# Second routing of a vision tower: line rows compared one by one against a number per partition, token list ahead of the tiles' experts

### What does this kernel compute?

```python
def _L1_ffn_ref(x, Wr, W1, b1, W2, b2):
    T = B * S                                   # 2048 tokens
    x_flat = x.reshape(T, D)
    gate_logits = x_flat @ Wr
    topw, topi = jax.lax.top_k(gate_logits, TOP_K)          # TOP_K = 2
    topw = jax.nn.softmax(topw, axis=-1)
    combine = jnp.zeros((T, N_EXPERTS), dtype=x.dtype)
    combine = combine.at[jnp.arange(T)[:, None], topi].add(topw)
    h = jax.nn.relu(jnp.einsum('td,edh->eth', x_flat, W1) + b1[:, None, :])
    y = jnp.einsum('eth,ehd->etd', h, W2) + b2[:, None, :]
    out = jnp.einsum('te,etd->td', combine, y)
    return out.reshape(B, S, D)
```

### Which lines change?

`line` holds the line numbers in float32 in place of bfloat16. The 32 groups of `onto_line` are written by 32 `tensor_scalar` instructions (128 x 128 each, the line number being an operand of one number per partition) in place of 4 `tensor_tensor` instructions (128 x 1024 each, both inputs broadcast); TensorE is still released after every 8 groups. The three instructions that finish the slot tiles' experts (`of_tile`, `of_tile_i`) stand behind the three that make `token_i` from the bank, in place of ahead of them.

```diff
-        line16 = sb("line16", [P, 2, NT], BF16)
+        line = sb("line", [P, 2, NT])
...
-                link(nc.vector.scalar_tensor_tensor(line16[:, :, :], column16[:, :, :], -float(P), place[:, :, :],
+                link(nc.vector.scalar_tensor_tensor(line[:, :, :], column16[:, :, :], -float(P), place[:, :, :],
                                                     ALU.mult, ALU.add))
...
-                for c in range(2 * NT // CHUNK):
-                    grid = [P, CHUNK, P]
-                    these = slice(c * CHUNK, (c + 1) * CHUNK)
-                    nc.vector.tensor_tensor(
-                        onto_line[:, these, :],
-                        line16[:, :, :].rearrange("p k t -> p (k t)")[:, these].unsqueeze(2).broadcast_to(grid),
-                        iota16[:, :].unsqueeze(1).broadcast_to(grid), ALU.is_equal).then_inc(on_lines, 1)
+                for n in range(2 * NT):
+                    ins = nc.vector.tensor_scalar(onto_line[:, n, :], iota16[:, :],
+                                                  line[:, n // NT, n % NT:n % NT + 1], None, ALU.is_equal)
+                    if n % CHUNK == CHUNK - 1:
+                        ins.then_inc(on_lines, 1)
...
-                link(nc.vector.tensor_reduce(of_tile[:, :], over, AX.X, ALU.add))
-                link(nc.vector.tensor_scalar(of_tile[:, :], of_tile[:, :], NE1 - 1.0, None, ALU.min))
-                nc.vector.tensor_copy(of_tile_i[:, :], of_tile[:, :]).then_inc(tile_known, 1)
 
                 dve.wait_ge(table8, 1)
                 found = bank[7][:, 0:SLOT_TILES]
                 link(nc.vector.tensor_scalar(table[:, 0, :], found, 0.0, idle_row[:, 0:1], ALU.is_equal, ALU.mult))
                 link(nc.vector.scalar_tensor_tensor(table[:, 1, :], found, -1.0, table[:, 0, :], ALU.add, ALU.add))
                 nc.vector.tensor_copy(token_i[:, :], table[:, 1, :]).then_inc(table_known, 1)
+
+                link(nc.vector.tensor_reduce(of_tile[:, :], over, AX.X, ALU.add))
+                link(nc.vector.tensor_scalar(of_tile[:, :], of_tile[:, :], NE1 - 1.0, None, ALU.min))
+                nc.vector.tensor_copy(of_tile_i[:, :], of_tile[:, :]).then_inc(tile_known, 1)
```

### What did one profiled run look like?

The page is one execution under the profiler, slowest core; times in us unless marked ns, Lnnn a source line. Parts: engine busy times, 40 slices in busy tenths (PEclk is TensorE's granted clock), DMA queues, the critical chain, the costliest instruction groups (busy, mean ns, idle before and its releaser), DMA issues. The chain is left out here.

```text
span 760.7 us, 14554 instructions
## 1 busy us (share of the span) xinstructions
PE 640.1 (84%) x4576; PEld 464.7 (61%) x4576; DVE 418.5 (55%) x1098; ACT 259.4 (34%) x644; POOL 184.6 (24%) x218
## 2 busy tenths in 40 slices
PE   6699998949988999999948316586799999999991
PEld 6589997948864555555524214473377777777771
DVE  0156665147847666565568898687544444444440
ACT  0123333414541111111237785541133434344440
POOL 3012121042223000000004450000334454455422
PEclk9799999558989999999965555555799999999997
DMA  9833221245002000000032153897112322332223
GB/s 290 153 94 96 88 82 22 47 119 75 8 1 33 1 1 0 1 0 1 0 90 67 21 51 56 201 276 233 51 27 49 51 43 47 51 48 42 49 22 99
DMA packets 94520, 51.09 MB, mean 67 GB/s; under 512 B 68117, under 2 KB 86710, under 8 KB 94422
## 3 DMA queue, kind: packets, MB, share of 16 engines
q1 hardware_dynamic: 81058, 36.47, 20.4%
q0 software_dynamic: 10048, 11.51, 8.7%
q10 hardware_dynamic: 3348, 2.28, 1.3%
HBM read 35.52 MB, written 13.31 MB: 64 GB/s over the span
## 5 line engine op out<-in xcount | busy, mean ns | idle before, releaser
L1871 POOL DMA_INDIRECT sums_of<-xn,token_i x39 | 61.8, 1584 | 99.9 <-ACT xn L1849 94.4
L1780 PE MATMUL bank<-weights,big 128*128 x468 | 82.7, 327 | 1.4 <-ACT big L1840 1.4
L1026 DVE SCALAR_TENSOR_TENSOR h<-bank,comb,h 128x192 f32<-128x192 f32 x144 | 50.4, 411 | 56.1 <-PE bank L940 56.1
L1780 PEld LDWEIGHTS bank<-weights,big 128*128 128x128 f32 x468 | 75.1, 190 | 2.2 <-issue 2.2
L927 PE MATMUL bank<-xnT,weights 128*128 128x512 f32 x144 | 69.8, 608 | 0.5 <-PEq L490 0.5
L968 ACT ACTIVATE qks<-bank 128x512 f32<-128x512 f32 x36 | 21.5, 597 | 131.3 <-PE bank L931 127.6
L940 PEld LDWEIGHTS bank<-weights,qks 128*128 128x128 f32 x288 | 47.0, 194 | 28.9 <-issue 19.0
L940 PE MATMUL bank<-weights,qks 128*128 128x192 f32 x288 | 57.7, 345 | 2.6 <-DVE h L1026 2.6
L1755 PE MATMUL bank<-qks,big 128*128 x156 | 57.0, 488 | 0.7 <-ACT big L1826 0.6
L1864 POOL DMA_INDIRECT xnT<-x_rows,token_i x39 | 38.2, 980 | 74.4 <-DVE token_i L1630 62.8
L1840 ACT ACTIVATE big<-bank,b1c 128x128 f32<-128x128 f32 x117 | 34.4, 365 | 46.7 <-PE bank L1769 46.7
(11 more groups left out here) (290 smaller groups left out, 1190.4 us busy)
## 6 DMA issues: line engine op xcount, KB each, us to landing
xload<-in_x SPq DMA_DIRECT2D x16, 384.0 KB, 3.2
weights<-in_L_ffn_W SPq DMA_DIRECT2D x8, 576.0 KB, 7.2
big<-in_L_tok_proj_weight SPq DMA_DIRECT2D x4, 576.0 KB, 8.1
weights<-vbd SPq DMA_DIRECT2D x4, 576.0 KB, 8.0
qks<-in_L_ffn_W SPq DMA_DIRECT2D x4, 576.0 KB, 5.3
qks<-in_L_ffn_W SPq DMA_DIRECT2D x12, 192.0 KB, 5.8
v_scratch<-vt POOLq DMA_DIRECT2D x32, 48.0 KB, 2.1
pos_scratch<-big SPq DMA_DIRECT2D x8, 192.0 KB, 1.9
```

The lines of the kernel that those rows point to most:

```text
L1026: nc.vector.scalar_tensor_tensor(tile, bank[6 + k // 2][:, (k % 2) * E:(k % 2 + 1) * E], comb[:, ds(blk * TPB + k, 1), e:e + 1].rearrange( ...
L1780: mm = nc.tensor.matmul(bank[6 + u][:, 0:E], hiddenT[:, u, c * P:(c + 1) * P], w2_all[:, ds(expert, 1), c, :].rearrange("p a n -> p (a n)" ...
L1871: pool.indirect_dma_start(out=sums_of, out_offset=bass.IndirectOffsetOnAxis(ap=token_i[:, t:t + 1], axis=0), in_=xn[:, t % 2, :], in_offse ...
```

### How fast was the old version?

| what | value |
|---|---|
| timed, median of 3 | 761.43 us |
| the profiled execution: its own time, its span | 762.38 us, 760.7 us |
| TensorE matmuls busy | 640.1 us (84%) |
| VectorE busy | 418.5 us (55%) |
| ScalarE busy | 259.4 us (34%) |
| GpSimd busy | 184.6 us (24%) |
| mean granted TensorE clock | 0.848 |
| the stage of the change | about 525 to 544 us |
| slot tiles' products | about 543 us to the end |

### What happened to the run time?

The edit hardly moved the run time (+0.2%).

| | kernel before | changed kernel |
|---|---|---|
| timed, median of 20 runs each | 761.12 us | 763.25 us |
| lowest to highest | 759.55 to 764.06 us | 761.44 to 764.99 us |
| profiled execution: its own time, its span | 762.38, 760.7 us | 763.89, 762.2 us |
| mean granted TensorE clock | 0.848 | 0.851 |

The ratio is 1.002 with a 95% interval of 1.0011 to 1.003: the changed kernel is slower by about 0.2%, 0.8 to 2.3 us (the medians alone differ by 2.1 us). It is a small loss, inside the 0.3% that the prediction called no change.

What follows compares the result with a forecast made beforehand. The prediction took the chain to run through VectorE alone, then TensorE, which bounds the slot tiles, so a shift reaches the end undiminished. Compares +0.6 us and order 0 gave 762.0 us, range 759.3 to 764.6.

Steps and rivals of the forecast that it cites:

- no change: Whole kernel: 762.0 us, no change that can be measured; chances 0.69 within 0.3%, 0.13 faster, 0.18 slower.
- The compares: VectorE before the list products: 32 compares at 160 to 195 ns apart take 5.2 to 6.3 us against 4.55.
- The alternative that the prediction named: VectorE compares: if they can start 110 ns apart, 32 take 3.6 us, 1 us less.
- The order: Ahead of the list's conversion: gathers start about 0.9 us earlier, worth 0 unless the 12 products without use shorten.
- The clock: First slot tiles: later rise leaves them at 1.2 GHz; with 1.7 us of compares, about 765 us; slower overall: chance 0.18.
- quick compares and an earlier rise: Compares and start of slot tiles: the clock case in the other direction, giving 759 us; faster overall: chance 0.13.
- The sum: Whole kernel: +0.6 us for the compares and 0 for the order, giving 762.0 us.

### Why was the prediction nearly right, and which step was off?

**The outcome.** The prediction said 762.0 us, 0.6 us above the kernel before, and no change beyond 0.3%. Timed 20 times each, the changed kernel took 763.25 us and the kernel before 761.12 us, ratio 1.002 (1.0011 to 1.003), a loss of 0.8 to 2.3 us. The main cause that the traces show is the price of 32 compares with a number per partition: 5.22 us of VectorE on the path that ends last, against 4.55 us for the four broadcast ones. That is 0.67 us; the rest of the timed loss is not tied to a cause.

**The compares: the reasoning and the size held.** The prediction priced an instruction that the kernel did not yet have from its relatives in the profile, at 245 to 280 ns, 160 to 195 ns from start to start, 5.2 to 6.3 us for 32, likelier the low end. Measured: 250 ns each, 163 ns apart, 5.22 us, so 0.67 us more. The alternative that the prediction named, starts 110 ns apart, is near what the same compare does against a constant: with 32 of these added to the changed kernel, they took 3.27 us, 102 ns from start to start. At that price 32 compares would have beaten the broadcast compares by 1.28 us; the number per partition adds 61 ns to each, 1.94 us in all, and turns that gain into the loss of 0.67 us. That run also showed that nothing swallows VectorE's time here: 3.27 us more of it made the stretch from the first compare to the first product with an expert's weights 3.34 us longer, and that kernel took 766.55 us against 762.16 us of the kernel before.

The Trainium skill, "VectorE: DVE Perf Modes", section "What auto-detection actually checks", says that an instruction with two tensor inputs gets its double rate only if every tensor is 16-bit with step 1 or -1, which the line numbers are not, each being read 128 times in a row; the trace of the four broadcast compares agrees, 4096 elements in 4.55 us being 0.90 per ns, below one per cycle at the 0.96 GHz that the page gives. By the Trainium skill, "VectorE: DVE Perf Modes", section "The TRN2 errata", 58 cycles and a quarter of 128 elements are 94 ns (an estimate from that page) for the compare with one tensor input; from start to start the constant ones measured 102 ns, the ones with a number per partition 163 ns. Why the number per partition costs more is not shown.

**The order: the step that missed.** The prediction said that the earlier gathers are worth nothing unless the 12 products without use shorten, because the chain goes from these products straight to the first transposes. It read the chain as if the gather had time to spare. It had none: in the kernel before, the load of the first gathered rows began after 0.69 us of idle, where 0.28 us is usual between these products. With the order alone changed, the idle fell to 0.28 us, and from the end of the products to the first product with an expert's weights it took 0.85 us in place of 1.02. Three traces with the old order have 1.02 to 1.08 us there, four with the new one 0.85 to 0.90 us. So the term is about -0.17 us in place of 0; it is too small for the times, where the order alone gave a ratio of 0.9988 (0.9974 to 1.0001), which can't be told from no change. Why not the 0.8 us by which the gather starts earlier: beside the gather run the 12 products, which then set the end. That both end within a few tenths was shown by leaving two of the products out of the kernel before: TensorE waited 1.68 us for the gather, and the stretch from the first compare to the first product with an expert's weights was 11.18 us, no shorter than the 11.19 us with all twelve.

**The clock: the rival that did not happen.** The strongest way to slower was a clock that rises later, with the slot tiles starting at 1.2 GHz and the kernel at about 765 us. That total leaves 1.9 us for the clock, for which the prediction gave no working, and it lies just outside the stated range of 759.3 to 764.6 us, as do the 759 us given for quick compares and an earlier rise. In the two traces of the changed kernel it reached 2.4 GHz at about 544.7 and 543.5 us, within 0.4 us of the end of the products without use and ahead of the first product with an expert's weights, which ran in 1.55 us for four as before. The danger is real, though: with two of those products left out, the clock fell while TensorE waited for the gather, the same four took 2.92 us, and the kernel lost 2.2 us (1.1 to 3.3). The Trainium skill, "TensorE: Matmul & The Clock Gate", Part 1, has the clock at half rate after idleness and at full rate after sustained work; the trace agrees, with a granted clock of 0.96 in the stretch of the wait and 0.50 in the one behind it.

**The sum.** The compares' +0.67 us and the order's -0.17 us make +0.50 us, near the prediction's +0.6 us. The stretch from the first compare to the first product with an expert's weights grew by 0.47 us in the first trace and by 0.30 us in a second trace of the same kernel (11.66 and 11.49 against 11.19 us); what is missing to 0.50 us is that the products without use took 5.09 and 4.92 us in place of 5.12, the latter because the clock rose before their end.

The timed loss of 0.8 to 2.3 us is more than the stretch shows. In the first trace 0.73 us stood ahead of the first compare, and 0.52 us of that was there 24 us after the program's start, at a copy that is the same in both kernels; in a second trace of the changed kernel the same copy came 0.64 us earlier. Across eight traces the first compare (or, in one, the added ones) started anywhere from 531.16 to 534.09 us, and with 28 small instructions added to the kernel before it started earlier, at 532.32 us. So in the trace this part is scatter between executions. For the times that isn't shown: timed again, the whole change gave 1.0009 (0.9998 to 1.0019), the two intervals have 0.8 to 1.4 us in common, and a few tenths of a microsecond outside the stretch stay open.

### What carries over to other kernels?

Before a broadcast product is split into many instructions, price one of them with its real operands: the kind of scalar operand counted for 61 of 163 ns here, more than a third, while the same compare against a constant would have won. In a chain of waits an engine that runs filler work hides the transfer that lands beside it: compare the idle time just before the first use of the transferred data with the usual spacing before its slack is called zero or large. Filler that holds the clock has to last until the data is in; two products too few cost 2.2 us (1.1 to 3.3) here.

### What did the runs show of the hardware that was not expected?

In one trace, after products that had already brought the clock up to 2.4 GHz, TensorE waited 1.68 us for data and did nothing but two transposes for 2.8 us; the clock then stood at 1.2 GHz just as the work began, and that cost four products 1.37 us (2.92 against 1.55). A VectorE compare of 128 x 128 bfloat16 with a number per partition started every 163 ns, the same with a constant every 102 ns. And filler is not neutral in time: the same 12 products took 4.92 us where the clock rose 0.3 us before their end and 5.12 us where it rose behind it.
